# The expert's bias by a VectorE add from a table on all partitions, in place of two matmuls a tile

**Profiler page.** How to read it: one execution, slowest core, us unless ns; L and a number is a source line. 1 busy time by engine, 2 the same in 40 slices (tenths; PEclk the granted TensorE clock), 3 DMA queues, 4 the chain that set the end, 5 groups by cost and what they waited for, 6 DMA issues and landing times.

```text
span 1245.3 us, 16777 instructions; the slowest of 8 cores (1227.9 to 1245.3 us)
## 1 busy us (share of the span) xinstructions
PE 1006.6 (81%) x5558; PEld 469.4 (38%) x5558; DVE 548.2 (44%) x801; ACT 313.1 (25%) x420; POOL 228.6 (18%) x200
## 2 busy tenths in 40 slices
PE   3369999999999956999547845978898988888973
PEld 0025554445545422444224422533333333333431
DVE  0165564556412444886689874612222222222220
ACT  2023333433346322344111121111111111111110
POOL 3100000000000100000000002444444444444432
PEclk9989999999999988999768777989889989889896
DMA  9998265363040599555954565567877777877664
GB/s 211 245 214 185 71 119 98 90 135 83 29 68 1 92 200 207 170 169 154 199 136 137 165 150 118 104 115 142 148 138 137 135 131 146 152 133 136 120 119 70
DMA packets 59614, 167.20 MB, mean 134 GB/s; under 512 B 8064, under 2 KB 8064, under 8 KB 59536
## 3 DMA queue, kind: packets, MB, share of 16 engines
q0 software_dynamic: 35888, 95.03, 44.5%
q1 hardware_dynamic: 23648, 71.10, 18.8%
HBM read 132.12 MB, written 67.65 MB: 160 GB/s over the span
## 4 chain that ended last, share of the span: by engine, by line
PE 46%; DMA 26%; DVE 13%; issue 8%; SPq 2%; POOL 2%; ACT 2%; DVEq 0%; POOLq 0%; ACTq 0%
DMA out<-ysb,idx 9%; PE psA L350 9%; PE psB L350 9%; DMA hg<-h2scr,idx 7%; PE psA L523 6%; PE psB L523 5%; DMA xo<-x 5%; DMA WM<-wmod 3%; PE psC L410 3%; DVE ysb L900 2%; PE psA L410 2%; DVE xo L716 2%; PE psB L410 2%; DVE ffst L719 2%; POOL out L1076 2%
## 5 line engine op out<-in xcount | busy, mean ns | idle before, releaser
L1076 POOL DMA_INDIRECT out<-ysb,idx x78 | 123.7, 1586 | 262.8 <-DVE ysb L900 176.2
L523 PE MATMUL psA<-EXP,hgT 128*128 x624 | 160.6, 416 | 9.0 <-ACT hgT L1036 4.0
L523 PE MATMUL psB<-EXP,hgT 128*128 x624 | 158.5, 412 | 9.5 <-DVE ysb L900 4.6
L900 DVE SCALAR_TENSOR_TENSOR ysb<-psA,wsl,gb 128x1024 f32<-128x1024 f32 x39 | 50.1, 1284 | 183.7 <-PE psA L528 177.2
L900 DVE SCALAR_TENSOR_TENSOR ysb<-psB,wsl,gb 128x1024 f32<-128x1024 f32 x39 | 50.1, 1284 | 167.3 <-PE psB L528 160.8
L350 PE MATMUL psA<-WK,H1T 128*128 128x512 bf16 x512 | 117.3, 383 | 0.0
L350 PE MATMUL psB<-WQ,H1T 128*128 128x512 bf16 x512 | 115.7, 379 | 0.0
L523 PEld LDWEIGHTS psA<-EXP,hgT 128*128 128x128 bf16 x624 | 64.8, 105 | 89.4 <-issue 35.1
L523 PEld LDWEIGHTS psB<-EXP,hgT 128*128 128x128 bf16 x624 | 64.2, 104 | 88.9 <-issue 33.5
L1036 ACT ACTIVATE hgT<-psT 128x1024 bf16<-128x1024 bf16 x39 | 39.9, 1024 | 197.6 <-PE psT L503 197.6
L1036 ACT ACTIVATE hgT<-psC 128x1024 bf16<-128x1024 bf16 x39 | 39.9, 1024 | 193.4 <-PE psC L503 193.4
(11 more groups left out here) (166 smaller groups left out, 1184.5 us busy)
## 6 DMA issues: line engine op xcount, KB each, us to landing
xb<-x SPq DMA_DIRECT2D x32, 512.0 KB, 6.7
xo<-x SPq DMA_DIRECT2D x32, 512.0 KB, 5.4
EXP<-expw POOLq DMA_DIRECT2D x8, 2048.0 KB, 31.5
out<-xo SPq DMA_DIRECT2D x32, 512.0 KB, 3.8
WM<-wmod SPq DMA_DIRECT2D x16, 512.0 KB, 28.4
WMB<-wmod POOLq DMA_DIRECT2D x4, 2048.0 KB, 21.3
h2scr<-h2b SPq DMA_DIRECT2D x32, 256.0 KB, 5.7
WK<-wk POOLq DMA_DIRECT2D x8, 256.0 KB, 22.0
```

The costliest lines, as they stand in the source:

```text
L523: t.matmul(halves(y)[h], hgT[i % 3][:, k, :], pieces[w][0], start=(k == 0), stop=False)
L900: v.scalar_tensor_tensor(ysb[i % 4], psAB[i % 2], wsl[n][:, j:j + 1], gb2[n], ALU.mult, ALU.mult).then_inc(v_y, 1)
L1076: g.indirect_dma_start(dout, bass.IndirectOffsetOnAxis(idx[n][:, j:j + 1], 0), ysb[i % 4], None, compute_op=ALU.add).then_inc(d_y[n], 16)
```

**Starting point.**

| what | us |
|---|---|
| median of 3 runs | 1245.59 (1244.25 to 1250.04) |
| the profiled execution: time | 1246.86 |
| its span on the slowest core | 1245.3 |
| TensorE matmul busy | 1006.6 |
| VectorE busy | 548.2 |
| GpSimd busy | 228.6 |

**Computes.**

```python
h = _layernorm(x, axis=-1) * (1 + cb) + sb
scores = jnp.maximum((h @ gate_W + gate_b) / TEMP, EPS)
p = jax.nn.softmax(scores, axis=-1)
...                                   # comb: weights of the two best experts, else 0
y = jnp.einsum('bsd,edf->bsef', h, expert_W) + expert_b
out = jnp.einsum('bsef,bse->bsf', y, comb) / K
x = x + gb * out
```

**Patch.** The two bias matmuls of a tile and the one-hot `eone` that selected the bias row are gone. The biases of all experts are loaded as a table `brep` onto all 128 partitions, by one DMA that GpSimd issues ahead of the first gather. VectorE loads the tile's expert number into a register, adds that row of the table to the matmul's result, writes ysb, and scales it in place. TensorE's wait for a free PSUM buffer is on the add, the scatter's wait is on the scaling.

```diff
-            for h in range(2):
-                m = t.matmul(halves(y)[h], eone[n][0:NEXP, j:j + 1].to_broadcast([NEXP, 128]),
-                             halves(ball8)[h], start=False, stop=True)
             m.then_inc(t_y, 1)
...
-                t.wait_ge(v_y, i - 1)
+                t.wait_ge(v_y, 2 * (i - 1) - 1)
...
-            v.scalar_tensor_tensor(ysb[i % 4], psAB[i % 2], wsl[n][:, j:j + 1],
+            if i == 0:
+                v.wait_ge(d_bex, 16)
+
+            v.reg_load(bias_of, eoff[n][0:1, j:j + 1])
+            ev = v.snap(bias_of, min_val=0, max_val=NEXP - 1)
+            bias = brep[:, bass.ds(ev, 1), :][:, 0, :].bitcast(BF16)
+            place = bass.RegisterHandle(v.lower_ap(bias).regref, v.engine)
+            v.tensor_tensor(ysb[i % 4], psAB[i % 2], bias, ALU.add).then_inc(v_y, 1)
...
+            v.wait_ge(v_y, 2 * i + 1)
+            v.scalar_tensor_tensor(ysb[i % 4], ysb[i % 4], wsl[n][:, j:j + 1],
                                    gb2[n], ALU.mult, ALU.mult).then_inc(v_y, 1)
...
-            g.wait_ge(v_y, i + 1)
+            g.wait_ge(v_y, 2 * (i + 1))
...
-        g.wait_ge(t_o, NU)
-        g.dma_start(ball8, dball).then_inc(d_bex, 16)
+        g.wait_ge(v_x1, X1 * NU)
+        g.wait_ge(t_g, NU)
+        g.wait_ge(d_x1w[1], 16 * NT)
+        for k in range(2):
+            g.wait_ge(d_h2w[k], 16 * NT)
+        g.dma_start(brep.rearrange("p e f -> p (e f)").bitcast(BF16), dball.rearrange("(o e) f -> o (e f)", o=1).to_broadcast([128, NEXP * HID])).then_inc(d_bex, 16)
         for i in range(3):
             gather(i)
```

More of the change, by code:

```diff
@@ L46 @@
 MID = 8
-RT_D, RT_M, RT_WT, RT_POS, RT_E, RT_OH, RT = 4, 10, 31, 37, 42, 42, 77
+RT_D, RT_M, RT_WT, RT_POS, RT_E, RT_OH, RT = 4, 10, 31, 37, 41, 41, 76
 ROW_AT = {8: 2, 13: 3, 19: 4, 22: 5}
@@ L124, in build_program @@
     gb2 = [at(f"gb2{n}", [128, HID], BF16, SC + 14336 + 2048 * n) for n in range(N_SEQ)]
-    ball8 = at("ball8", [NEXP, HID], BF16, SC + 18432)
     ysb = [at(f"ysb{i}", [128, HID], F32, SC + 20480 + 4096 * i) for i in range(3)]
@@ L136, in build_program @@
     ysb += [at("ysb3", [128, HID], F32, RE)]
+    brep = at("brep", [128, NEXP, 2 * HID], U8, RE + 4096)
     esb = at("esb", [128, 128], F32, RE + 8192)
@@ L175, in build_program @@
     eoff = [place_at(f"eoff{n}", [128, NJ], I32) for n in range(N_SEQ)]
-    eone = [place_at(f"eone{n}", [128, NJ], BF16) for n in range(N_SEQ)]
     assert START + top <= 229344, top
@@ L514, in expert @@
                     t.wait_ge(d_ex[e], 16)
-                t.wait_ge(d_bex, 16)
             if i < 2:
@@ L522, in expert @@
                 k, h = divmod(w, 2)
-                t.matmul(halves(y)[h], hgT[i % 3][:, k, :], pieces[w][0],
-                         start=(k == 0), stop=False)
+                m = t.matmul(halves(y)[h], hgT[i % 3][:, k, :], pieces[w][0],
+                             start=(k == 0), stop=(k == NCHUNK - 1))
                 if ev is not None:
                     nxt.append(piece(ev, w))
-            for h in range(2):
-                m = t.matmul(halves(y)[h], eone[n][0:NEXP, j:j + 1].to_broadcast([NEXP, 128]),
-                             halves(ball8)[h], start=False, stop=True)
             m.then_inc(t_y, 1)
@@ L853, in place @@
             v.wait_ge(v_rt, b + 40)
-            v.tensor_scalar(eone[n], r.E, cc(C_P, 1), None, ALU.is_equal).then_inc(v_rt, 1)
             v.tensor_scalar(eoff[n], r.E, 0.0, None, ALU.add).then_inc(v_rt, 1)
@@ L884, in finish @@
             v.tensor_scalar(r.E, tab[:, 0:NJ], 0.0, None, ALU.is_equal).then_inc(v_rt, 1)
-            v.wait_ge(v_rt, b + 75)
+            v.wait_ge(v_rt, b + RT_OH + 33)
             v.scalar_tensor_tensor(idx[n], r.E, cc(C_P + n, 1), tab[:, 0:NJ],
@@ L899, in combine @@
                 v.wait_ge(d_x1w[0], 16 * NT)
-            v.scalar_tensor_tensor(ysb[i % 4], psAB[i % 2], wsl[n][:, j:j + 1],
+            if i == 0:
[5 more added lines that the diff above has]
+            v.tensor_tensor(ysb[i % 4], psAB[i % 2], bias, ALU.add).then_inc(v_y, 1)
+            for reg in (place, v.get_value_cache().lookup(bias.offset.val.left).val, ev.val):
+                v.free_register(reg)
+            v.wait_ge(v_y, 2 * i + 1)
+            v.scalar_tensor_tensor(ysb[i % 4], ysb[i % 4], wsl[n][:, j:j + 1],
                                    gb2[n], ALU.mult, ALU.mult).then_inc(v_y, 1)
+        bias_of = v.alloc_register("bias_of")
         v.memset(onesb, 1.0).then_inc(v_one, 1)
```

**Effect.** Run time went up by 4.5%.

The changed kernel takes 1301.18 us (median of four executions, 1299.41 to 1302.47). The ratio to the kernel before is 1.0447, 95% interval 1.0408 to 1.0485: slower by 4.5%, about 56 us. Now and then the cores of one die run at a lower clock and an execution takes several per cent longer (the kernel before once took 1327.39 us); the times here leave such executions out.

The account below looks back on a forecast made before the run. The prediction took a chain of waits looping over three tiles, 17.04 us a loop, to set the middle. It added 24 us of longer loop and 20 us of table transfer to 1245.6, giving 1290 us (1264 to 1316).

Parts of the forecast that it names:

- a longer loop: Middle, alternating sequences: VectorE's added latency lengthens the three-tile loop of waits, costing 20 to 28 us, 24 in the sum.
- the table's transfer ahead of the first gather: Before the first tile: the 2048 KB bias table delays the first gather in the same queue; all engines wait about 20 us.
- the price of one loop: Three-tile loop of 17.04 us: add 1.22, 0.17 to its dependent, register work 0.7, less matmuls 0.60, so 1.5 us more.
- the stretch over which it counts: Middle, about 836 to 1162 us: these 326 us hold about 19 loops, and the chain mostly runs in them.
- in a third of the middle, saving and cost cancel: About a third of the middle runs on TensorE alone, where removed matmuls and later PSUM release cancel; leaves 20 to 28 us.
- The two ends: First and last ten tiles: scatters of one sequence follow one another, so nothing is gained; no term in the sum.
- The way to a faster kernel that was named: Table comes in beside the gathers, TensorE sets the middle: 58 tiles save 0.55 us each, about 1215 us; chance of faster 0.04.

**Why the prediction was right in its mechanism, and which terms were off.**

The forecast was 1290 us (1264 to 1316): 24 us from a longer loop and 20 us from the table's transfer ahead of the first gather. Measured are 1301.18 us, about 56 us more than before. Both costs exist and add; the price of one loop was nearly right, the stretch over which it counts was taken too short, and the transfer was priced too high.

**The main cause is that VectorE's added latency lies in a loop of dependent steps over three tiles, though VectorE itself is half idle.** Combine of tile i, scatter issue, gather of tile i+4, its transposes, the matmuls of tile i+3, combine of tile i+3: that is the loop. With gathers issued one tile earlier, so that the loop closes over four tiles, the changed kernel took 1190.48 us and the kernel before 1177.02: of 56 us only 13.5 remain, and the 58 tiles in the middle, where the two sequences alternate, took no longer with the change (257.3 us) than without it (263.7). With three ahead they took 358.7 against 323.3.

**The parts of the loop.** The forecast let the loop grow by 1.5 us: an add of 1.22, 0.17 to its dependent operation, a register load of 0.3 to 1.5 (likeliest 0.7, for which no row had a price), less 0.60 for the two bias matmuls that go. On the chain of waits, from gather to gather, the mean loop grew by 1.4, from 17.20 to 18.62 us. VectorE's start to the next gather is 1.34 longer, the register work puts 0.54 between the last matmul and the add, and the bias matmuls give 0.55 back. Two parts that the forecast did not have nearly cancel: from the transposes to the last matmul it is 0.42 longer, at a lower mean granted clock in the middle (0.87 instead of 0.93), and the gather lands 0.32 sooner. So the size of 1.5 is partly luck. With the same row of the table for every tile, so without the register load, the changed kernel took 1276.07 us; its middle was 17.7 us shorter and its mean loop 0.81. Of the 0.81, 0.56 is the register work itself, and 0.34 lies between the transposes and the last matmul. The clock was 0.885 there; whether that explains the 0.34 stays open.

**The step that failed: in a third of the middle, saving and cost cancel.** The forecast counted about 19 loops in the middle and let only 20 to 28 us of their growth through, because in a third of the stretch TensorE alone set the pace. The step forgot that a longer loop also takes over stretches that TensorE had set: whole loops on the chain went from between 5 and 12 per core to between 14 and 19. On average three tiles took 323.3/19.3 = 16.7 us before, half a us less than the loop, and 18.6 after, as long as the loop. That is 1.83 more over the whole middle: 35.4 us where 24 were likeliest. Some 27 of them are the longer loop (1.42 for each of 19.3), and about 8 the stretches that it took over. With the two bias matmuls left out of the kernel before, and nothing else changed, the middle fell by 13.4 us, so their saving was real, and smaller than what replaced it.

**The two ends.** For the ten first and ten last tiles the forecast named no gain and its sum had no term; they took 2.0 and 3.5 us more. With the same row for every tile they were back at 64.6 and 70.9 us (65.0 and 69.8 before), but the kernel before without its bias matmuls had 66.5 and 72.0 with less work to do. So neither the loss nor its cause is clear of the noise.

**The transfer.** Forecast were 20 us, from a transfer of the same size that took 21.3. The stretch from the first gather's issue to the first scatter's grew by 15.2 us, of which 13.2 came back when the table was filled by VectorE instead of loaded. The table itself landed 20.1 us after its issue, so its size was right. But the gather behind it landed 19.9 us after its own issue, where it took 5.3 with the table not loaded, and those 5.3 us are spent in either kernel: 14.6 are lost, not 20. That fits the Trainium skill, "DMA: Bandwidth & Descriptors", section "Two DMAs through the same engine are not ordered": within one queue of one DMA engine, descriptors start in order. No run tells this order from the two transfers simply sharing the DMA engines. The way to a faster kernel that was named, a table that comes in beside the gathers and a middle set by TensorE, did not happen in either half.

Measured against the forecast, the middle and the ends cost 17 us more and the transfer 5 less. The two errors partly hide one another, so the total, 11 us off, looks better than its parts.

**What to carry to other kernels.**

An engine that is idle half the time can still set the pace: look in the chain of waits for the period at which the same steps return, count how many tiles one period covers, and price an added operation by its latency in that loop, over the whole stretch that the longer loop will then set. Before work is moved between engines, ask how many tiles the loop closes over; here gathers issued one place earlier were worth 63 us to the kernel before, more than the 56 that the change cost. And a constant table loaded in front of the first dependent transfer of a stage, in the same queue, can delay that stage by most of its transfer time: here by 13 to 15 of 20.1 us, the rest being what the delayed gather takes anyway.

**What the runs showed of the hardware that had not been expected.**

A gather that GpSimd begins to issue shortly after VectorE has begun the in-place scaling takes twice as long to issue. The timeline of the kernel after (core 6):

```profile
1102.79 1.28 DVE L906 SCALAR_TENSOR_TENSOR ysb<-ysb,wsl,gb 128x1024 f32<-128x1024 f32 x1
1102.92 2.01 POOL L1070 DMA_INDIRECT hg<-h2scr,idx  x1 [0.30 <-issue]
...
1107.12 0.99 POOL L1070 DMA_INDIRECT hg<-h2scr,idx  x1 [0.31 <-issue]
1107.13 1.28 DVE L906 SCALAR_TENSOR_TENSOR ysb<-ysb,wsl,gb 128x1024 f32<-128x1024 f32 x1
```

The first gather starts 0.13 us behind the scaling and takes 2.01 us, the second starts 0.01 us ahead of it and takes 0.99; VectorE's operation takes 1.28 us both times. The old combine read PSUM and one large SBUF tensor, the scaling reads two from SBUF, and the gather reads its indices there.

Over all cores of the changed kernel it depends on when the gather begins. Begun 0.1 to 0.2 us into a scaling, it took 2.0 us on average (121 gathers), and 0.7 to 0.8 us into one, 1.40 us (12): both end about 0.9 us behind the scaling, nearly the 0.99 us of an undisturbed gather. Begun during the new add, which reads PSUM and one SBUF tensor, the gather took 0.99 us (69), and during the old combine in the kernel before 1.00 us (11).

The Trainium skill, "SBUF — State Buffer", section "Who interferes with whom", says that a VectorE instruction with two SBUF inputs contends with a GpSimd instruction that reads SBUF, and that the one issued first goes ahead; these numbers agree. The slow gather of 1102.92 landed after 5.17 us all the same. On the chain, too, gathers landed no later in the changed kernel (5.64 us to the transposes on average) than before (5.96), so no cost of it is shown here.
